# Cross attention and a quantized feed-forward layer on one core: loops of units replaced by an unrolled order with feed-forward in quads of tiles

## Chip, core and metric

The kernel runs on one core of one Trainium2 chip. The metric is the device time of one execution in microseconds. The core has five engines with an instruction queue each: TensorE (PE, matrix products and transposes, results in PSUM), VectorE (DVE), ScalarE (ACT), GpSimd (POOL) and SyncE (SP), which here issues loads and stores. They meet only through semaphores, and each takes its own queue in order.

## The reference

x is 2 x 1024 x 256, the context 2 x 77 x 192, all in float32. With a plain layer normalization `ln` (no gamma, eps 1e-5):

```
q = ln(x) @ Wq;  k = ctx @ Wk;  v = ctx @ Wv            # 8 heads of 64
x = x + softmax(q k^T / 8) v @ Wo + bo
r = ln(x)                                               # the feed-forward block gets ln(x)
h = ln(r) * gamma + beta                                # and normalizes it again
w = (int - 128) * scale                                 # groups of 128 rows
x = x + r + 0.5 * (silu(h @ w1 + b1) @ w2 + b2)         # 256 -> 1024 -> 256
```

## The kernel before

**Algebra.** The 2048 rows of x are 16 tiles of 128. Wq and K are multiplied once into M = Wq K^T (256 x 616 per batch, 616 = 8 heads x 77 keys), V and Wo into VW (616 x 256 per batch, padded to five chunks of 128 rows). A tile's scores are then xn @ M, and its attention output is probs @ VW. The output bias bo is one row more of VW, written by a product of a one-hot row (`bias_hot`, L862), and a column of ones stands in `probs` for it. For accuracy each float32 operand of the big products is split into a high part of type float32r and a low part (value minus high), and three products high*high, high*low, low*high are made. ScalarE copies the high part out of PSUM, VectorE subtracts for the low part; for y both are in SBUF and GpSimd subtracts (`lower_y`, L340).

**Order.** Work goes in units `a` of two tiles (UT = 2, eight units). For a unit: normalize x (`normalize_x`, VectorE, L523), transpose it (4 transposes, L749), split it; scores (`scores`, L755, 24 products of 308 columns); subtract the row maximum (`shift_scores`, L559); exponential (`exponentials`, L411); sums and reciprocals (`invert_sums`, L570); multiply (`normalize` on GpSimd, L312); transpose the probabilities (10 transposes, L768); attention output (30 products of 256 columns, L777); add to x and take statistics (`add_attention`, L592); reciprocal root on GpSimd (`rsqrt2`, L320); `make_hn` (L607) makes the doubly normalized rows for the feed-forward block and `make_ln` (L613) the singly normalized ones, which GpSimd adds to x along with b2/2 (`residual`, L331). Then h is transposed, multiplied by gamma and split (`h_hi` L421, `h_lo` L581); fc1 in four groups of two hidden chunks (`fc1_pair`, L788, 48 products of 256 columns per unit, two banks `hid`); silu and high part (`hidden`, L438); fc2 for each tile (24 products of 256 columns, L803); the finished tile is stored by SP. beta enters as w1^T beta, made by 32 products of two columns (L946) and added to b1.

**Preparation.** Weights come in as integers and scales. ScalarE subtracts 128 (L462, L483), GpSimd multiplies by the scale (L309, L358), ScalarE makes the high part (L473, L488), GpSimd the low one (L351, L365).

**What sets the order.** The order of each engine is written out by hand: a first stretch for preparation and unit 0, then `step(1, first=True)`, hardware loops over units 2 to 6, and `step(LAST, last=True)`. In a step TensorE does scores of unit a, second tile of fc2 of unit a-2 with the h transposes in its midst, fc1 of unit a-1 with the probability transposes of a between its halves, attention of a, transposes of x for a+1, first tile of fc2 of a-1 (L927 to L973). ScalarE's table holds either the exponential or silu; a one-element silu (`table_probe`, L495) asks for the silu table ahead of time; the table is changed twice per unit.

## Time and profile before

| | |
|---|---|
| three runs | 212.34 us median (211.09 to 214.21) |
| profiled execution | 213.01 us in its own time, span 211.2 us |
| mean granted TensorE clock | 0.968 of full |
| busy: PE, DVE, ACT, POOL | 93%, 69%, 52%, 55% of the span |
| transfers | 10.65 MB, nearly all reads ended by 27 us |

Engine rows give busy time; a matrix product is pipelined, so the length of one in the timeline is longer than the distance to the next, and counts divided into the length of a stretch are the pace. The chain of waits goes back from the last instruction of the span to what released it, again and again; its pieces are shown in order of time.

### The profile page before, as it was taken

What the parts mean: (1) busy time and instruction counts of PE and PEld (TensorE: products, weight loads), DVE (VectorE), ACT (ScalarE), POOL (GpSimd) and SP (SyncE); (2) the same over time, 40 slices, a digit from 0 to 9 for tenths busy, and PEclk for the clock granted to TensorE, in tenths of its full rate; (3) what the DMA queues carried; (4) which work ended last, traced back from release to release, by engine and by line L of the source; (5) the groups of instructions that cost most, each with busy time, mean ns of one, the idle gap of its engine ahead of it and who ended that gap; (6) DMA issues with size and microseconds to landing.
All of it is one profiled execution on the core that took longest, in us unless ns stands there. A gap on an engine that the chain in (4) does not pass through costs nothing.

```text
span 211.2 us, 4222 instructions
## 1 busy us (share of the span) xinstructions
PE 197.5 (93%) x1505; PEld 192.7 (91%) x1505; DVE 146.2 (69%) x286; ACT 110.6 (52%) x195; POOL 115.7 (55%) x111
## 2 busy tenths in 40 slices
PE   6999974985999999999999999999999999998995
PEld 5998764975999989999999999999999999997994
DVE  0497999788698598478757865995599469345351
ACT  2046572452295279517951794288348735850470
POOL 7034891894296848464756475557447724825400
PEclk9999998896599999999999999999999999999999
DMA  5999900000000000000000000000000000000101
GB/s 181 330 401 384 294 3 0 3 0 0 0 0 3 28 0 28 0 25 0 25 0 27 1 25 3 25 25 0 0 25 25 0 2 25 25 3 0 50 3 50
DMA packets 7707, 10.65 MB, mean 50 GB/s; under 512 B 488, under 2 KB 6415, under 8 KB 7567
## 3 DMA queue, kind: packets, MB, share of 16 engines
q1 hardware_dynamic: 7047, 9.69, 13.4%
q10 hardware_dynamic: 648, 0.79, 1.2%
q8 instruction: 8, 0.13, 0.3%
q14 instruction: 4, 0.03, 0.0%
HBM read 8.38 MB, written 2.10 MB: 50 GB/s over the span
## 4 chain that ended last, share of the span: by engine, by line
PE 79%; DVE 13%; POOL 3%; DMA 2%; issue 2%; ACT 1%; DVEq 0%; POOLq 0%
PE hid L799 23%; PE tok L814 14%; PE tok L785 14%; PE work L765 9%; PE work L751 4%; PE work L773 4%; PE tok L990 3%; DVE xn L526 3%; DVE hn L604 3%; PE hid L946 2%; DMA ctx_sb<-in_ctx 2%; DVE probs L566 2%; DVE vw_lo L547 1%; PE tok L831 1%; PE hid L831 1%
## 5 line engine op out<-in xcount | busy, mean ns | idle before, releaser
L345 POOL TENSOR_TENSOR y_lo<-q_sb,y_hi 128x512 fp32r<-128x512 f32 x28 | 36.3, 1299 | 9.2 <-ACT y_hi L450 7.6
L799 PE MATMUL hid<-hT_hi,w_hi 128*128 128x256 f32 x128 | 37.9, 296 | 0.3 <-DVE hT_lo L585 0.3
L799 PE MATMUL hid<-hT_lo,w_hi 128*128 128x256 f32 x128 | 36.5, 285 | 0.0
L799 PE MATMUL hid<-hT_hi,w_lo 128*128 128x256 f32 x128 | 36.4, 285 | 0.0
L317 POOL TENSOR_TENSOR probs<-probs,rsum 128x616 f32<-128x616 f32 x16 | 19.2, 1220 | 25.5 <-DVE rsum L576 25.5
L446 ACT ACTIVATE q_sb<-hid,b_eff 128x256 f32<-128x256 f32 x64 | 26.7, 470 | 11.0 <-PE hid L799 11.0
L414 ACT ACTIVATE probs<-probs 128x616 f32<-128x616 f32 x16 | 11.5, 720 | 31.2 <-DVE probs L566 31.2
L814 PE MATMUL tok<-w_hi,y_hi 128*128 128x256 f32 x96 | 27.7, 289 | 0.0
L814 PE MATMUL tok<-w_lo,y_hi 128*128 128x256 f32 x96 | 26.7, 278 | 0.0
L814 PE MATMUL tok<-w_hi,y_lo 128*128 128x256 f32 x96 | 26.7, 278 | 0.0
L799 PEld LDWEIGHTS hid<-hT_hi,w_hi 128*128 128x128 f32 x128 | 24.9, 194 | 0.7 <-DVE hT_lo L585 0.5
L799 PEld LDWEIGHTS hid<-hT_lo,w_hi 128*128 128x128 f32 x128 | 24.9, 195 | 0.0
L799 PEld LDWEIGHTS hid<-hT_hi,w_lo 128*128 128x128 f32 x128 | 24.8, 193 | 0.0
L785 PE MATMUL tok<-vw_hi,pT_hi 128*128 128x256 f32 x80 | 23.3, 291 | 0.0
L785 PE MATMUL tok<-vw_lo,pT_hi 128*128 128x256 f32 x80 | 23.0, 287 | 0.0
L785 PE MATMUL tok<-vw_hi,pT_lo 128*128 128x256 f32 x80 | 23.0, 287 | 0.0
L526 DVE TENSOR_SCALAR xn<-x_sb,mv,rstd 128x256 f32 (+1 forms) x16 | 21.7, 1399 | 0.0
L450 ACT ACTIVATE y_hi<-q_sb 128x512 fp32r<-128x512 f32 x32 | 20.2, 632 | 1.0
L765 PE MATMUL work<-m_hi,xT_hi 128*128 128x308 f32 x64 | 19.6, 306 | 0.0
L765 PE MATMUL work<-m_lo,xT_hi 128*128 128x308 f32 x64 | 19.5, 304 | 0.0
L765 PE MATMUL work<-m_hi,xT_lo 128*128 128x308 f32 x64 | 19.5, 304 | 0.0
L597 DVE TENSOR_TENSOR x_sb<-tok,x_sb 128x256 f32 (+1 forms) x16 | 6.8, 423 | 16.9 <-PE tok L785 16.9
(131 smaller groups left out, 528.4 us busy)
## 6 DMA issues: line engine op xcount, KB each, us to landing
q_sb<-in_L_ffn_fc_q SPq DMA_DIRECT2D x2, 1024.0 KB, 12.0
...
```

What stands on the lines that cost most here:

```text
L317: nc.gpsimd.tensor_tensor(p, p, rsum[:, j, :].unsqueeze(2).to_broadcast([P, HEADS, J]), ALU.mult).then_inc(norm_done, 1)
L345: nc.gpsimd.tensor_tensor(y_lo[:, two, :], y[:, two, :], f32(y_hi[:, two, :]), ALU.subtract).then_inc(y_lo_done, 1)
L414: nc.scalar.activation(probs[:, j, 0:HJ], probs[:, j, 0:HJ], ACT.Exp).then_inc(exp_done, 1)
L446: last = nc.scalar.activation(y[:, m, :], hid[p % 2][:, q * W:(q + 1) * W], ACT.Silu, bias=b1_eff[:, m:m + 1])
L450: nc.scalar.activation(y_hi[:, 2 * p:2 * p + 2, :], y[:, 2 * p:2 * p + 2, :], ACT.Copy).then_inc(y_hi_done, 1)
L526: ins = nc.vector.tensor_scalar(xn[:, j, :], x_sb[:, bass.ds(t, 1), :], mv1[:, bass.ds(t, 1), 0], rstd1[:, bass.ds(t, 1)], ALU.subtract, A ...
L751: ins = nc.tensor.transpose(work[slot][:, c * W + j * P:c * W + (j + 1) * P], src[:, j, c * P:(c + 1) * P], ident[:, :])
L765: ins = mm(o, xt[:, c, j * P:(j + 1) * P], m[:, b, c, h, :], start=n == 0, stop=n == len(steps) - 1)
L773: ins = nc.tensor.transpose(work[PROB_SLOT[j]][:, m * P:(m + 1) * P], probs[:, j, m * P:(m + 1) * P], ident[:, :])
L785: ins = mm(tok[j][:, 0:D], p[:, j, m, :], v[:, b * JC + m, :], start=n == 0, stop=n == len(steps) - 1)
L799: ins = mm(hid[p % 2][:, q * W:(q + 1) * W], w[:, c, m * P:(m + 1) * P], h[:, c, :], start=n == 0, stop=n == len(steps) - 1)
L814: ins = mm(tok[j][:, 0:D], s[:, m, j * P:(j + 1) * P], w[:, m, :], start=n == 0, stop=n == 3 * M - 1)
```

## The change

Nothing is in a hardware loop any more: every engine's instructions are written out for its units. Algebra and order both change.

- x is transposed raw. Wq^T is multiplied by 256 and has its row sum subtracted (`sum_wq` on VectorE, `center_wq` on ScalarE), which centers x; 1/256 and 1/8 stand in M's scale, and the reciprocal deviation of the row is the scale of the exponential. `normalize_x` goes.
- The output bias is split and copied by SP into the bias row of the values' last chunk, in place of the one-hot product.
- gamma, beta and b1 come by strided transfers of four bytes an element (1,536 elements) in place of three contiguous ones and a transpose. gamma and beta are applied on ScalarE in PSUM, so the 32 beta products go.
- The first residual is x * (1 + rstd) - mean * rstd on ScalarE (`residual`), b2/2 on GpSimd (`add_b2`). `make_ln` goes; three small GpSimd instructions for scale and shift come (in `rsqrt2`).
- Dequantization is one VectorE instruction per half weight.
- Feed-forward goes in quads f of four tiles (NF = 4). The first and the last quad do fc1 in halves of 256 columns, as before, with h of the second unit transposed after the first four groups; the two middle quads do fc1 with 512 columns: 48 products a quad. y has four slots of 512 columns. The two fc1 banks H0 and H1 also take the transposes of x and h; T0 and T1 take attention output and fc2.

The new orders and the functions that they call, where they are new (GpSimd, ScalarE, VectorE, TensorE; `halves(f)` is true for f = 0 and 3, NA = 8 units):

```diff
-ins = nc.vector.tensor_scalar(xn[:, j, :], x_sb[:, bass.ds(t, 1), :], mv1[:, bass.ds(t, 1), 0],
-ins = mm(o, bias_hot[0:1, :], bo_sb[0:1, :], start=False, stop=True)
-ins = mm(r[:, 2 * m:2 * m + 2], w[:, c, m * P:(m + 1) * P], beta_parts[:, c, :],
...
+            pool.wait_ge(rstd2_done, a + 1)
+            nc.gpsimd.tensor_scalar(res_scale[:, o, :], rstd2[:, o, 0, :], 1.0, None, ALU.add).then_inc(shift_done, 1)
+            nc.gpsimd.tensor_scalar(neg_rstd2[:, o, :], rstd2[:, o, 0, :], -1.0, None, ALU.mult).then_inc(neg_rstd_done, 1)
+            pool.wait_ge(neg_rstd_done, a + 1)
+            nc.gpsimd.tensor_tensor(res_shift[:, o, :], mv2[:, o, :, 0], neg_rstd2[:, o, :], ALU.mult).then_inc(shift_done, 1)
...
+        rsqrt1(0)
+        pool.wait_ge(b2_in, 16)
+        nc.gpsimd.tensor_scalar(b2_half[:, :], b2_half[:, :], 0.5, None, ALU.mult).then_inc(b2_done, 1)
+        rsqrt1(1)
+        normalize(0, 0)
+        normalize(0, 1)
+        lower_w1(0)
+        rsqrt2(0)
+        lower_w1(1)
+        normalize(1, 0)
+        normalize(1, 1)
+        pool.wait_ge(b2_done, 1)
+        add_b2(0)
+        rsqrt1(2)
+        lower_w2(0)
+        rsqrt2(1)
+        lower_w2(1)
+        for f in range(NF):
+            a = UT * f + 2
+            if a < NA:
+                normalize(a, 0)
+                normalize(a, 1)
+            lower_y(f, 0)
+            lower_y(f, 1)
+            add_b2(a - 1)
+            for n in range(2, M):
+                lower_y(f, n)
+            if f == 0:
+                rsqrt1(3)
+            if a < NA:
+                rsqrt2(a)
+                normalize(a + 1, 0)
+                normalize(a + 1, 1)
+                add_b2(a)
+                rsqrt2(a + 1)
...
+        def center_wq(n):
+            r = wait_filled(act, f"WQ{n}")
+            act.wait_ge(neg_sum_done, n + 1)
+            for q in range(2):
+                k = 2 * n + q
+                ins = nc.scalar.activation(wqT[:, k, :], r[:, q * D:(q + 1) * D], ACT.Identity,
+                                           bias=neg_sum[:, k:k + 1], scale=float(D))
+            ins.then_inc(freed[place[f"WQ{n}"][0]], 1)
...
+        def exponential(a, j):
+            t = a * UT + j
+            act.wait_ge(freed[f"S{j}"], 2 * a + 1)
+            if a in (0, 1, 2, 4) and j == 0:
+                act.wait_ge(rstd1_done, x_group_of(a) + 1)
+            nc.scalar.activation(probs[:, j, 0:HJ], probs[:, j, 0:HJ], ACT.Exp, scale=rstd1[:, t:t + 1]).then_inc(exp_done, 1)
...
+        def h_hi(a):
+            r = wait_filled(act, f"HT{a}")
+            for c in range(C):
+                ins = nc.scalar.activation(r[:, c * W:(c + 1) * W], r[:, c * W:(c + 1) * W], ACT.Identity,
+                                           bias=beta_sb[:, c:c + 1], scale=gamma_sb[:, c:c + 1])
+            ins.then_inc(h_done, 1)
+            act.wait_ge(h_done, a + 1)
+            cols = slice((a % 2) * W, (a % 2 + 1) * W)
+            nc.scalar.activation(hT_hi[:, :, cols], r[:, :].rearrange("p (c n) -> p c n", c=C), ACT.Copy).then_inc(h_hi_done, 1)
+        def residual(a):
+            act.wait_ge(shift_done, 2 * a + 2)
+            act.wait_ge(hn_done, a * UT + UT)
+            for j in range(UT):
+                t, o = a * UT + j, a % 2
+                nc.scalar.activation(x_sb[:, t, :], x_sb[:, t, :], ACT.Identity, bias=res_shift[:, o, j:j + 1],
+                                     scale=res_scale[:, o, j:j + 1]).then_inc(res_part, 1)
...
+            else:
+                nc.scalar.activation(y[:, slot, :], r[:, :], ACT.Silu, bias=b1_sb[:, n:n + 1]).then_inc(freed[place[name][0]], 1)
+                wait_freed(act, name)
+                nc.scalar.activation(y_hi[:, n, :], y[:, slot, :], ACT.Copy).then_inc(y_hi_done, 1)
...
+        center_wq(0)
+        center_wq(1)
+        x_hi(0)
+        for n in range(4):
+            m_hi_part(0, n)
+        act.wait_ge(bo_in, 16)
+        nc.scalar.activation(bo_hi[:, :], bo_sb[:, :], ACT.Copy).then_inc(bo_hi_done, 1)
+        vw_hi_part(0, 0)
+        exponential(0, 0)
+        vw_hi_part(0, 1)
+        exponential(0, 1)
+        vw_hi_part(0, 2)
+        x_hi(1)
+        for n in range(4):
+            m_hi_part(1, n)
+        prob_hi(0, 0)
+        prob_hi(0, 1)
+        for c in range(C):
+            act.wait_ge(w1_done, c + 1)
+            nc.scalar.activation(w1_hi[:, c, :], w1_sb[:, c, :], ACT.Copy).then_inc(w1_hi_done, 1)
+        exponential(1, 0)
+        exponential(1, 1)
+        for n in range(3):
+            vw_hi_part(1, n)
+        act.wait_ge(vec_in, 16 * 3)
+        h_hi(0)
+        residual(0)
+        prob_hi(1, 0)
+        prob_hi(1, 1)
+        x_hi(2)
+        for n in range(2):
+            half = slice(n * M // 2, (n + 1) * M // 2)
+            act.wait_ge(w2_done, n + 1)
+            nc.scalar.activation(w2_hi[:, half, :], w2_sb[:, half, :], ACT.Copy).then_inc(w2_hi_done, 1)
+        exponential(2, 0)
+        exponential(2, 1)
+        for f in range(NF):
+            a = UT * f + 2
+            nc.scalar.activation(table_probe[:, :], neg_half[:, 0:1], ACT.Silu)
+            for n in range(4):
+                hidden(f, n)
+            if f in (0, NF - 1):
+                h_hi(a - 1)
+            if f == NF - 1:
+                residual(a - 1)
+            if a < NA:
+                prob_hi(a, 0)
+                prob_hi(a, 1)
+            if f == 0:
+                residual(1)
+            for n in range(4, M):
+                hidden(f, n)
+            if a < NA:
+                nc.scalar.activation(table_probe[:, :], neg_half[:, 0:1], ACT.Exp)
+                x_hi(a + 1)
+                exponential(a + 1, 0)
+                exponential(a + 1, 1)
+                h_hi(a)
+                residual(a)
+                prob_hi(a + 1, 0)
+                prob_hi(a + 1, 1)
+                if a + 2 < NA:
+                    x_hi(a + 2)
+                    exponential(a + 2, 0)
+                    h_hi(a + 1)
+                    exponential(a + 2, 1)
+                    residual(a + 1)
...
+        def dequantize(q_sb, s_sb, rows, done):
+            nc.vector.scalar_tensor_tensor(q_sb[:, rows, :].bitcast(F32), q_sb[:, rows, :], -ZERO_POINT, s_sb[:, rows, :],
+                                           ALU.add, ALU.mult).then_inc(done, 1)
...
+        stats1(0)
+        sum_wq(0)
+        sum_wq(1)
+        dve.wait_ge(vT_zeroed, 1)
+        place_v(0)
+        place_v(1)
+        x_lo(0)
+        for n in range(4):
+            m_lo_part(0, n)
+        dve.wait_ge(bo_hi_done, 1)
+        nc.vector.tensor_tensor(bo_lo[:, :], bo_sb[:, :], f32(bo_hi[:, :]), ALU.subtract).then_inc(bo_split, 1)
+        stats1(1)
+        shift_scores(0, 0)
+        vw_lo_part(0, 0)
+        shift_scores(0, 1)
+        vw_lo_part(0, 1)
+        invert_sums(0, 0)
+        invert_sums(0, 1)
+        vw_lo_part(0, 2)
+        x_lo(1)
+        for n in range(4):
+            m_lo_part(1, n)
+        prob_lo(0, 0)
+        prob_lo(0, 1)
+        dve.wait_ge(q1_in, 16)
+        dve.wait_ge(s1_in, 16 * C)
+        for c in range(C):
+            dequantize(q1_sb, s1_sb, slice(c, c + 1), w1_done)
+        shift_scores(1, 0)
+        shift_scores(1, 1)
+        add_attention(0, 0)
+        invert_sums(1, 0)
+        add_attention(0, 1)
+        invert_sums(1, 1)
+        for n in range(3):
+            vw_lo_part(1, n)
+        make_hn(0)
+        h_lo(0)
+        prob_lo(1, 0)
+        prob_lo(1, 1)
+        stats1(2)
+        x_lo(2)
+        dve.wait_ge(q2_in, 16)
+        dve.wait_ge(s2_in, 16)
+        for n in range(2):
+            dequantize(q2_sb, s2_sb, slice(n * M // 2, (n + 1) * M // 2), w2_done)
+        add_attention(1, 0)
+        shift_scores(2, 0)
+        add_attention(1, 1)
+        shift_scores(2, 1)
+        make_hn(1)
+        invert_sums(2, 0)
+        invert_sums(2, 1)
+        for f in range(NF):
+            a = UT * f + 2
+            if f == 0:
+                h_lo(1)
+                stats1(3)
+            if f == NF - 1:
+                h_lo(a - 1)
+            if a < NA:
+                prob_lo(a, 0)
+                prob_lo(a, 1)
+                x_lo(a + 1)
+                add_attention(a, 0)
+                add_attention(a, 1)
+                shift_scores(a + 1, 0)
+                make_hn(a)
+                shift_scores(a + 1, 1)
+                finish_tile(f, 0)
+                h_lo(a)
+                invert_sums(a + 1, 0)
+                invert_sums(a + 1, 1)
+                finish_tile(f, 1)
+                prob_lo(a + 1, 0)
+                prob_lo(a + 1, 1)
+                finish_tile(f, 2)
+                if a + 2 < NA:
+                    x_lo(a + 2)
+                add_attention(a + 1, 0)
+                add_attention(a + 1, 1)
+                if a + 2 < NA:
+                    shift_scores(a + 2, 0)
+                    make_hn(a + 1)
+                    finish_tile(f, 3)
+                    h_lo(a + 1)
+                    shift_scores(a + 2, 1)
+                    invert_sums(a + 2, 0)
+                    invert_sums(a + 2, 1)
+                else:
+                    make_hn(a + 1)
+                    finish_tile(f, 3)
+            else:
+                for t in range(QT):
+                    finish_tile(f, t)
...
+            else:
+                if n == 0:
+                    wait_freed(pe, f"HT{UT * f}")
+                    wait_freed(pe, f"HT{UT * f + 1}")
+                r = emptied(name)
+                for i, (wt, ht, c) in enumerate(steps):
+                    ins = mm(r[:, :], wt[:, c, n * P:(n + 1) * P], ht[:, c, :], start=i == 0, stop=i == len(steps) - 1)
+            fill(name, ins)
...
+        x_transposes(0)
+        for name in ("K0", "K1", "WQ0", "WQ1"):
+            wait_freed(pe, name)
+        for n in range(4):
+            make_m(0, n)
+        scores(0, 0)
+        scores(0, 1)
+        pe.wait_ge(wo_in, 16)
+        wait_freed(pe, "V0")
+        wait_freed(pe, "V1")
+        for n in range(3):
+            make_vw(0, n)
+        x_transposes(1)
+        for n in range(4):
+            make_m(1, n)
+        pe.wait_ge(probs_ready, 1)
+        prob_transposes(0, 0)
+        prob_transposes(0, 1)
+        scores(1, 0)
+        scores(1, 1)
+        attention_out(0, 0)
+        attention_out(0, 1)
+        for n in range(3):
+            make_vw(1, n)
+        h_transposes(0)
+        prob_transposes(1, 0)
+        prob_transposes(1, 1)
+        x_transposes(2)
+        scores(2, 0)
+        attention_out(1, 0)
+        attention_out(1, 1)
+        scores(2, 1)
+        pe.wait_ge(w1_split, C)
+        for f in range(NF):
+            a = UT * f + 2
+            for n in range(4):
+                fc1(f, n)
+            if f in (0, NF - 1):
+                h_transposes(a - 1)
+            if a < NA:
+                prob_transposes(a, 0)
+                prob_transposes(a, 1)
+            for n in range(4, M):
+                fc1(f, n)
+            if f == 0:
+                pe.wait_ge(w2_split, 2)
+            if a == NA:
+                for t in range(QT):
+                    fc2(f, t)
+                continue
+            x_transposes(a + 1)
+            attention_out(a, 0)
+            attention_out(a, 1)
+            scores(a + 1, 0)
+            scores(a + 1, 1)
+            fc2(f, 0)
+            h_transposes(a)
+            fc2(f, 1)
+            fc2(f, 2, range(4))
+            prob_transposes(a + 1, 0)
+            prob_transposes(a + 1, 1)
+            fc2(f, 2, range(4, M))
+            if a + 2 < NA:
+                x_transposes(a + 2)
+            attention_out(a + 1, 0)
+            attention_out(a + 1, 1)
+            if a + 2 < NA:
+                scores(a + 2, 0)
+                fc2(f, 3)
+                h_transposes(a + 1)
+                scores(a + 2, 1)
+            else:
+                fc2(f, 3)
```

## Rows read from the trace of the kernel before

**Rows 1.** Chain of waits: start us, length us, engine, tile, line, count
```profile
51.27 4.06 PE hid L946 x20
...
141.69 1.09 PE work L773 x10
142.78 2.83 PE hid L799 x24
145.62 3.59 PE tok L785 x30
149.20 0.44 PE work L751 x4
149.64 2.74 PE tok L814 x24
152.38 3.40 PE work L765 x24
...
208.63 0.42 DVE x_sb L625
```

**Rows 2.** Timeline of PE: start, length, operation, count, idle before and releaser
```profile
34.37 0.85 PE L840 MATMUL hid<-kT,wqT 128*128 128x154 f32 x4 [3.75 <-DVE vw_lo L547]
...
50.16 1.12 PE L751 MATMUL work<-ident,hn 128*128 128x128 f32 x4 [3.63 <-DVE hn L604]
```

**Rows 3.** Timeline of DVE and of POOL, 26 to 50 us
```profile
26.63 5.89 DVE L526 TENSOR_SCALAR xn<-x_sb,mv,rstd 128x256 f32<-128x256 f32 x2
...
45.17 4.93 DVE L604 TENSOR_SCALAR hn<-x_sb,mv,rstd 128x256 f32<-128x256 f32 x2
...
27.85 4.52 POOL L351 TENSOR_TENSOR w_lo<-w_sb,w_hi 128x2048 fp32r<-128x2048 f32 x1
...
45.46 4.50 POOL L365 TENSOR_TENSOR w_lo<-w_sb,w_hi 128x2048 fp32r<-128x2048 f32 x1
```

**Rows 4.** Windows: stretch, length, busy of each engine, granted clock, transfers
```profile
34.00:38.00 4.00, 3.63 (x18) 3.40 (x18) 3.57 (x7) 2.11 (x4) 0.00 (x0) 0.62 0.00 0
...
50.00:59.00 9.00, 8.84 (x42) 8.85 (x43) 6.66 (x15) 3.73 (x7) 2.18 (x2) 0.51 0.00 0
```

**Rows 5.** Timeline of PE: transposed vectors, and one bias product
```profile
16.41 0.22 PE L903 MATMUL tok<-ident,vec_rows 12*128 12x12 f32 x1
...
28.16 0.69 PE L862 MATMUL hid<-bo_sb,bias_hot 1*128 1x256 f32 x2
```

**Rows 6.** Timeline of DVE, 150 to 159 us
```profile
150.52 0.69 DVE L557 TENSOR_TENSOR xT_lo<-work,xT_hi 128x512 fp32r<-128x512 f32 x1
...
155.81 0.80 DVE L564 TENSOR_REDUCE smax<-work 128x8 f32<-128x616 f32 x1
156.65 0.80 DVE L566 TENSOR_TENSOR probs<-work,smax 128x616 f32<-128x616 f32 x1
...
158.62 0.78 DVE L573 TENSOR_REDUCE ssum<-probs 128x8 f32<-128x616 f32 x1
```

**Rows 7.** Timeline of ACT, 144 to 160 us
```profile
144.39 0.84 ACT L446 ACTIVATE q_sb<-hid,b_eff 128x256 f32<-128x256 f32 x2
145.26 0.63 ACT L450 ACTIVATE y_hi<-q_sb 128x512 fp32r<-128x512 f32 x1
...
149.68 0.60 ACT L419 ACTIVATE xT_hi<-work 128x512 fp32r<-128x512 f32 x1 [2.40 <-PE work L751]
...
156.96 0.84 ACT L425 ACTIVATE hT_hi<-work,vec_cols 128x256 fp32r<-128x256 f32 x2 [0.45 <-PE work L751]
157.68 0.72 ACT L414 ACTIVATE probs<-probs 128x616 f32<-128x616 f32 x1
158.42 1.28 ACT L495 ACT_TABLE_LOAD   x1
159.72 0.20 ACT L495 ACTIVATE table_probe<-neg_half 128x1 f32<-128x1 f32 x1
```

**Rows 8.** Timeline of POOL, first normalization of probabilities of a unit
```profile
159.72 1.22 POOL L317 TENSOR_TENSOR probs<-probs,rsum 128x616 f32<-128x616 f32 x1 [2.96 <-DVE rsum L576]
```

1000 lines of the change are left out of this document (381 added, 619 removed), and 4 rows, old and new, of the table order.

## The prediction

> **What bounds the kernel now.** I read the chain of waits first: nearly all of it is TensorE, and the reader is to see how short its pieces are once the loop runs [rows 1]. At full clock 24 fc1 products take 2.83 us, ten transposes of probabilities 1.09, 30 products of attention 3.59, four transposes 0.44, 24 products of fc2 2.74, 24 of scores 3.40. A unit of two tiles is 2 x 2.83 + 1.09 + 3.59 + 2 x 0.44 + 2 x 2.74 + 3.40 = 20.1 us with no hole. Then I read the timeline for where TensorE stands still: 3.75 and 3.63 us before the first fc1 [rows 2], each behind a VectorE normalization that took 5.89 or 4.93 us for two instructions while GpSimd split a weight [rows 3]. After each of them the granted clock is far below full: 0.62 and 0.51 as means of two stretches [rows 4], where the two levels are 2.4 and 1.2 GHz. That costs another 3.6 us up to the first fc1 (0.38 x 4.0 + 0.49 of the 5.3 us up to 55.3 is 4.1; less 0.5 for stretches in which nothing was issued). So up to 55.3 us, the end of the beta products in the chain [rows 1], there are 3.75 + 3.63 + 3.6 = 11.0 us of standing or half speed. The bound is TensorE's list of work plus its stops, and a change pays by either.
>
> **The list of work.** Every price is a row at full clock. *Removed:* the 32 products of beta (20 took 4.06 us at the low clock [rows 1], so 32 are 6.5 there and half that, 3.3, at full clock; 0.4 more for pipeline starts: 3.7), the two bias products of the values (each pair of passes 0.69 us long, pipelined behind its neighbours: 1.4) and the transposed vectors (0.22) [rows 5]: 5.3 us. *fc1 512 wide* in the two middle quads: 96 instructions in place of 192. A product of 256 columns takes 2.83/24 = 0.118 us, one of 308 columns 3.40/24 = 0.142. These lie on 1/2.4 ns per column plus 0.011 to 0.013 us; 512 columns so give 0.225, and 96 x (0.236 - 0.225) = 1.1 us is saved. The ends are 0 (cost by the column alone, all of the overhead kept) and 96 x 0.023 = 2.2 us (no overhead at all). The Trainium skill (TensorE: Matmul & The Clock Gate, "Wait — 56ns, not 53.3ns?") gives N/2.4 GHz plus 2.5 ns, by which 512 columns would be 0.216 us and the sum 0.9 us lower; the rows show a larger overhead here. Everything else that TensorE does stays: the same products for scores, attention, fc1 and fc2. Folding x's normalization, the residual on ScalarE and beta on ScalarE take work from VectorE and GpSimd, which run beside TensorE; I cost these at nothing and look at their order instead.
>
> **Up to the first fc1.** The new order puts before it what stood behind it: the third unit's scores (3.40), and the second unit's probability transposes (1.09), attention (3.59) and one set of x transposes (0.44), 8.5 us. The stops I find by following the four orders written in the diff, each engine in its own order, with row durations. The bank and split waits up to unit 0's scores, 1.8 us. The M1 products wait for VectorE, which does two score shifts (1.6 us each [rows 6]), two sums and a split between them: 1.9. Scores of unit 1 wait for the split of transposed probabilities: 0.9, and the VW1.2 product for its bank: 0.9. Then the worst: the rsqrt of unit 0 ends about 42.3 us (two dequantizations and two shifts are ahead of its statistics on VectorE), GpSimd next takes the second half of w1_lo (half of 4.52 [rows 3], 2.3 us), and unit 0's hn is held behind it as it is today. h transposes start at 46.3 and TensorE has stood 3.6 us. normalize(1, .) runs behind the same split. x transposes of unit 2 come at about 49.8; their high part waits on ScalarE for the beta/gamma step, the residual and two probability copies, the low part on VectorE for statistics of four tiles: scores(2, 0) starts at 54.3, 4.5 us after. All from 46.3 to some 58 us runs at 1.2 GHz, if it goes as [rows 4] show after a stop of that length: work of 2.8 us takes twice that. The sum is 1.8 + 1.9 + 0.9 + 0.9 + 3.6 + 4.5 + 2.8 = 16.4, against 11.0 today. The first fc1 starts at 55.3 + 8.5 - 5.3 + 5.4 = 63.9 us; a walk forward from zero gives 63.0, and I take **63.0**. Bounds of this term: 57.6 (stops as today) and 67.
>
> **The work behind it.** Ten score tiles 17.0, 12 attention tiles 21.6, 12 sets of probability transposes 6.5, five of x and seven of h 5.3, fc1 of four units in halves 22.9, two quads 21.6, fc2 of 16 tiles 43.9: 138.8 us.
>
> **The stops behind it.** *Quad start.* scores(a+2, 1) is the last thing before a quad's fc1, and ScalarE's order has that tile's exponential, the residual and the change of table ahead of the first silu. From the end of the scores: shift 156.65 + 0.80 - 155.81 = 1.64 [rows 6], begun 0.45 late because h_lo stands ahead of it; exponential 0.72, two residual activations 0.84, taken from h_hi's row, which is the nearest, table load and probe 1.48 [rows 7], a silu of 512 columns about 0.70 (between 0.60 for a copy of 512 and 0.84 for two silus of 256). Hence the bank comes free at 5.9 us, while two fc1 fills of 1.35 end at 3.15. TensorE waits 2.75, and 0.45 before the first fill. There are only two banks for fc1, so nothing else covers it. *x split.* x_hi(a+1) stands behind all eight hidden groups and a table load of 1.28, then 0.60 and x_lo 0.69: 0.1. *Second unit of a quad.* The sums of a+1 stand behind h_lo(a), which stands behind both exponentials; 158.62 to 159.72 is 1.1 us from sum to normalization, a normalization 1.22 [rows 6, 8], and TensorE has only fc2 tiles 0, 1 and half of 2 to cover: 0.8 + 0.65. So a middle quad loses 4.75 us, and there are two: 9.5. *Quad 0:* start 2.35, then HT1 is issued behind four fc1 groups and the next group waits for it: silu pair 0.84, copy 0.6, h_hi 0.84, its copy 0.6, h_lo 0.69, less the 1.5 us of probability transposes, 2.5; x split 0.35; the probability transposes 1.8: 7.0. *Last quad:* the same HT7 wait without transposes to cover it: 3.2. Together 19.7. Bounds: 8 (if the activations in a row overlap and VectorE runs ahead of my order) and 26.
>
> **Sum.** 63.0 + 138.8 + 19.7, and 2.6 from the last product to the end (today 211.2 - 208.63, [rows 1]): a span of 224.1 us. The profiled execution of before has 213.0 for a span of 211.2, so 225.9 in its own time; it lies 0.7 above the median of the runs shown. I forecast **225 us**, slower by 6%.
>
> **Rule against the change.** VectorE's normalization is seen waiting for GpSimd [rows 3]; no row has a VectorE operation with two inputs in SBUF while GpSimd runs. The new dequantization is one. In my walk GpSimd is idle at both w1 pieces (32 to 34 us) and has only the first half of w2_lo to begin at the second w2 piece, so its price is 0, with 2.3 us (that split) as the other end. The Trainium skill (SBUF — State Buffer, "SBUF: two separate sides") says that such an operation too takes the pair of ports that GpSimd needs, exclusively; by it the sum could be those 2.3 us higher.
>
> **Rivals.**
> *Shorter list wins, faster.* Place: the start of the middle quads and HT1. If hidden's banks come free before TensorE needs them (ScalarE's steps overlapped, or its exponential earlier than I have it), no stops are added, and only the list counts: 211.2 - 5.3 - 1.1 = 204.8 span, 206 us. If the prologue also loses one of today's two holes, 202. It decides once the stops behind the first fc1 stay under 9 us. For it: VectorE loses the xn work that makes today's first hole. Against: the order on ScalarE is written out and in order. Chance 0.12.
> *Half of it, no change.* The prologue keeps today's 11.0 us of stops, the quad stops are as I have them: 225 - 5.4 = 219.6; with a third off the quad stops too, 213. Chance 0.18.
> *As forecast:* 0.55.
> *The clock falls at each stop.* Six stops of 2.3 to 3.2 us; if the clock falls after each as it did after 3.75, at some 1.5 to 2 us each (0.38 x 4.0, [rows 4]) it is 235. For it: the two of today. Against: they are shorter. Chance 0.10.
> *DMA late.* The bias row is now copied by SP into the values behind 1,536 loads of four bytes; attention of unit 0 waits if that comes after 34.5 us. Unknown price, 0 to 5 us: 230. Chance 0.05.
>
> The range of 8 in 10 is 210 to 231: it drops most of the first rival and the clock's. Within 2% (208.1 to 216.6), which a measurement here can tell from no change, 0.17; faster 0.13; slower 0.70.
>
> **What the new profile would show.** First fc1 at 63 us, not 55; a TensorE wait of 2.5 to 3 us at the third fc1 group of each quad, released by a silu, right behind a table load; a wait of 2.5 to 3.2 for h_lo at the fifth group of quads 0 and 3; 512 wide products 0.225 us apart; a hole of 3 to 4 us ended by hn near 46 us and one of 4 to 5 us ended by x_lo near 54. If waits ahead of fc1 behind the silu are under 1 us, the forecast is wrong by its largest term; if the first fc1 is before 58 us, by the second.

## The result: slower by 10%, more than forecast

The changed kernel takes 234.61 us (median of 10 runs, 231.46 to 237.55) against 211.7 us (10 runs, 210.89 to 214.21) before: a ratio of 1.101 with an interval of 1.095 to 1.108. Executions of one kernel differ by some 3%, with the granted clock, and the ratios are of the faster ones of each kernel; the kernel before has its fastest only in later jobs, at 206 to 209 us and a clock of 0.975, where the changed kernel stands at 1.129 (`after3`, below). The forecast was 225 us, with a range of 210 to 231. The direction and most places of the stops were right, the size was not. The profiled execution took 234.04 us for a span of 232.2; the walk had 224.1, so 8.1 us are to be found.

The page of the changed kernel. The third line counts the granted clock in tenths of full speed:

```profile
span 232.2 us, 3508 instructions
...
PE 195.9 (84%) x1374; PEld 183.8 (79%) x1374; DVE 117.2 (50%) x238; ACT 115.2 (50%) x199; POOL 106.0 (46%) x128
...
PEclk9999999975997999999988999999999999998899
```

The `...` in the views marks lines left out. TensorE's clock is low in four places, where before it was low only ahead of the first fc1 [rows 4]. Its stops follow, from the timeline of TensorE (start, length, operation; the idle time before it and what ended that stand in brackets):

```profile
45.69 1.11 PE L741 MATMUL H<-ident,hn 128*128 128x128 f32 x4 [3.97 <-DVE hn L582]
...
54.53 0.60 PE L785 MATMUL scores<-m_hi,xT_hi 128*128 128x308 f32 x1 [5.09 <-DVE xT_lo L545]
...
68.67 0.38 PE L819 MATMUL H<-hT_hi,w_hi 128*128 128x256 f32 x1 [2.06 <-ACT y L421]
...
77.13 0.38 PE L819 MATMUL H<-hT_hi,w_hi 128*128 128x256 f32 x1 [2.31 <-DVE hT_lo L589]
...
99.03 0.77 PE L791 MATMUL scores<-ident,probs 128*128 128x128 f32 x5 [0.44 <-POOL probs L269]
...
113.87 0.47 PE L827 MATMUL H<-hT_hi,w_hi 128*128 128x512 f32 x1 [0.79 <-DVE hT_lo L589]
...
119.29 0.50 PE L827 MATMUL H<-hT_hi,w_hi 128*128 128x512 f32 x1 [2.38 <-ACT y L428]
...
166.67 0.50 PE L827 MATMUL H<-hT_hi,w_hi 128*128 128x512 f32 x1 [2.37 <-ACT y L428]
...
211.43 0.38 PE L819 MATMUL H<-hT_hi,w_hi 128*128 128x256 f32 x1 [3.48 <-DVE hT_lo L589]
```

Where two long stops stood ahead of the first fc1 [rows 2] there are again two: hn's with its old cause, and a new one for the low part of x. Behind it are five of 2.06 us and more where before none was over 1.02. The pieces of the chain that answer to [rows 1] (start, length, engine, tile, line, count):

```profile
102.82 3.60 PE T L805 x30
...
108.12 2.83 PE T L842 x24
...
110.95 0.45 PE H L741 x4
...
119.29 4.39 PE H L827 x12
123.67 1.33 PE scores L791 x10
125.00 5.62 PE H L827 x24
...
134.88 3.63 PE scores L785 x24
```

At full clock 24 products of 512 columns take 5.62 us, 0.234 each, twice what a product of 256 takes. The row of 119.29 is 12 such products, 2.81 us at that price, most of them at half speed. The windows just behind it and behind its twin of the next quad, at 166.67 (stretch, length, busy time of each engine, granted clock, transfers):

```profile
120.00:124.00 4.00, 4.00 (x14) 3.09 (x13) 0.00 (x0) 2.72 (x5) 4.00 (x4) 0.58 0.00 0
...
168.00:172.00 4.00, 4.00 (x24) 3.41 (x23) 0.26 (x1) 3.93 (x7) 4.00 (x4) 1.00 0.02 4
```

**An account of the whole span.** For each profiled execution I add up the idle times of TensorE's timeline, and take what the low clock costs as (1 - mean granted clock) x span. What is left is work at full speed. The third term counts low clock inside a stop too, 0.8 us of it before and 1.2 in the changed kernel. Each row of the table is one execution.

| kernel | span | stops (2 us and over) | clock | low clock costs | left |
|---|---|---|---|---|---|
| before | 211.2 | 11.1 (7.4) | 0.968 | 6.8 | 193.3 |
| changed | 232.2 | 33.8 (21.7) | 0.956 | 10.2 | 188.2 |
| v2, below | 207.4 | 16.6 (0) | 1.000 | 0 | 190.8 |
| v4, below | 203.0 | 11.9 (2.1) | 0.990 | 2.0 | 189.1 |

Between the executions of the first two rows the list of work did get 5.1 us shorter. None of the executions of the kernel before at 206 to 209 us was profiled, so how much of the 5.1 would be left beside one of them is open. Stops took back 22.7, and the clock 3.4 net: it lost 5.2 in the prologue (the stretch ahead of the first fc1) instead of 6.8, and 5.0 behind the first fc1, in three falls of 1.7, where before it lost nothing.

### The profile page after: what moved, and what is told of

Same layout as the page of the kernel before. It is cut to its first block, busy times and chain, and to the rows that moved or that the text cites. A ratio compares the mean times of both kernels' runs of the same rounds, so it can differ in the third digit from the quotient of the medians.

```text
span 232.2 us, 3508 instructions
## 1 busy us (share of the span) xinstructions
PE 195.9 (84%) x1374; PEld 183.8 (79%) x1374; DVE 117.2 (50%) x238; ACT 115.2 (50%) x199; POOL 106.0 (46%) x128
## 4 chain that ended last, share of the span: by engine, by line
PE 58%; ACT 18%; DVE 16%; issue 3%; POOL 3%; POOLq 0%; ACTq 0%; DVEq 0%
PE T L842 14%; PE scores L785 11%; PE H L819 8%; PE H L827 8%; PE T L805 7%; ACT H L397 3%; POOL probs L269 3%; ACT y L421 2%; PE scores L791 2%; PE H L741 2%; DVE hT_lo L589 2%; ACT hT_hi L402 2%; DVE probs L553 2%; ACT L485 2%; ACT L470 2%
## 5 line engine op out<-in xcount | busy, mean ns | idle before, releaser
L842 PE MATMUL T<-w_hi,y_hi 128*128 128x256 f32 x128 | 36.1, 282 | 0.0
L842 PE MATMUL T<-w_hi,y_lo 128*128 128x256 f32 x128 | 35.7, 279 | 0.0
L842 PE MATMUL T<-w_lo,y_hi 128*128 128x256 f32 x128 | 35.6, 278 | 0.0
L842 PEld LDWEIGHTS T<-w_lo,y_hi 128*128 128x128 f32 x128 | 24.1, 188 | 0.0
L842 PEld LDWEIGHTS T<-w_hi,y_hi 128*128 128x128 f32 x128 | 24.0, 188 | 0.0
L842 PEld LDWEIGHTS T<-w_hi,y_lo 128*128 128x128 f32 x128 | 24.0, 188 | 0.0
L805 PE MATMUL T<-vw_hi,pT_hi 128*128 128x256 f32 x80 | 23.3, 291 | 0.0
L805 PE MATMUL T<-vw_hi,pT_lo 128*128 128x256 f32 x80 | 22.8, 285 | 0.0
L805 PE MATMUL T<-vw_lo,pT_hi 128*128 128x256 f32 x80 | 22.8, 285 | 0.0
L303 POOL TENSOR_TENSOR y_lo<-y,y_hi 128x512 fp32r<-128x512 f32 x16 | 20.6, 1294 | 4.8 <-ACT y_hi L430 4.1
L300 POOL TENSOR_TENSOR y_lo<-y,y_hi 128x512 fp32r<-128x512 f32 x16 | 20.3, 1290 | 3.4 <-ACT y_hi L425 3.2
L819 PEld LDWEIGHTS H<-hT_hi,w_hi 128*128 128x128 f32 x64 | 13.7, 214 | 8.5 <-DVE hT_lo L589 6.3
## 6 DMA issues: line engine op xcount, KB each, us to landing
x_sb<-in_x SPq DMA_DIRECT2D x1, 1024.0 KB, 11.1
```

The lines of the kernel that those rows point to most:

```text
L300: nc.gpsimd.tensor_tensor(y_lo[:, two, cols], y[:, slot, :].rearrange("p (q c) -> p q c", q=2), f32(y_hi[:, two, cols]), ALU.subtract).the ...
L303: nc.gpsimd.tensor_tensor(y_lo[:, n, :], y[:, slot, :], f32(y_hi[:, n, :]), ALU.subtract).then_inc(y_lo_done, 1)
L805: ins = mm(r[:, 0:D], p[:, j, m, :], v[:, b * JC + m, :], start=n == 0, stop=n == len(steps) - 1)
L819: ins = mm(r[:, q * W:(q + 1) * W], wt[:, c, m * P:(m + 1) * P], ht[:, c, h * W:(h + 1) * W], start=i == 0, stop=i == len(steps) - 1)
L842: ins = mm(o, yt[:, m, t * P:(t + 1) * P], wt[:, m, :], start=m == 0 and i == 0, stop=m == M - 1 and i == 2)
```

## The experiments

`e_resid`, `e_fill2`, `e_halves` and `e_pool` change one thing of the changed kernel, `e_quads` and `e_prol` the order of one stretch, `v1` to `v4` more; `after2` and `after3` are the changed kernel once more. The ratios are to the kernel before, on the same chip. The code cuts show the moves that matter most.

**The residual moved.** Its two activations go from ahead of the table load to behind the second silu of the quad:

```diff
                     for n in range(4):
                         hidden(f, n)
+                        if n == 1 and 0 < f < NF - 1:
+                            residual(a - 1)
...
                             exponential(a + 2, 1)
-                            residual(a + 1)
```

> The changed kernel with the second unit's residual on ScalarE moved from before the change of table to after the second silu group, in the two middle quads. Theory A (the stop at the third fc1 group is ScalarE's chain exponential, residual, table, silu): the stop of 2.38 us shrinks by the two residual activations, 1.1, to 1.3, twice: 2.2 us faster; and up to 1.7 more if the granted clock then no longer falls in the first middle quad. Rival (the stop is set by VectorE's shift or by fc1 itself): no change.

Measured: 231.43 us, 1.114 (1.105 to 1.123), span 229.6. The changed kernel did not run beside it; in a later job on the same chip it is at 1.129 (1.112 to 1.145), and the intervals overlap, so the stops show the effect and the total alone does not. The timeline of TensorE, and then a window:

```profile
118.27 0.50 PE L828 MATMUL H<-hT_hi,w_hi 128*128 128x512 f32 x1 [1.39 <-ACT y L428]
```

```profile
120.00:124.00 4.00, 4.00 (x24) 3.40 (x23) 0.00 (x0) 3.94 (x8) 4.00 (x5) 1.00 0.00 0
```

Each of the two stops is 1.0 us shorter, close to the residual's own 1.08, and behind stops of 1.39 and 1.40 us the clock stays up in both quads. So the path is the one the forecast named: scores, shift, exponential, residual, table, silu.

**TensorE kept busy.** Products of the identity that nobody reads are put into the long waits behind the first fc1. They shorten no wait and lengthen the work:

```diff
+                def idle_work(count, f):
+                    wait_freed(pe, "AO1.0" if f == 0 else f"AO{UT * f + 1}.1")
+                    for _ in range(count):
+                        mm(ps["T0"][:, 384:512], ident[:, :], ident[:, :], start=True, stop=True)
...
                     for n in range(4):
+                        if n == 2 and f < NF - 1:
+                            idle_work(9, f)
                         fc1(f, n)
...
+                    if f in (0, NF - 1):
+                        idle_work(9 if f == 0 else 12, f)
```

> The changed kernel with products of the identity with itself (128 columns, float32) put on TensorE in its stops behind the first fc1, into columns of a bank that nothing uses then: nine (1.9 us at full clock) ahead of the third fc1 group of quads 0 to 2 and the fifth of quad 0, twelve ahead of the fifth of quad 3. Theory A (the granted clock falls because TensorE stands 2.1 to 3.5 us there; 1.4 + 1.7 + 1.7 us were lost behind the first fc1): granted clock 1.00 from 66 us on, 4 to 5 us faster than the changed kernel. Rival (it falls for another reason, or the added products delay what waits): no change or up to 2 us slower.

> The changed kernel unaltered, as the common measure of this group: 232 to 236 us, ratio to the kernel before 1.10 to 1.13, with the stops where they were (2.4 us ahead of the third fc1 group of quads 1 and 2, 3.5 us in quad 3). All theories expect the same, except that the stretches at low clock behind those stops may lie elsewhere than in the first profile.

Measured in one job: `e_fill2` 230.04 us (229.45 to 230.74), 1.109 (1.099 to 1.119); the changed kernel beside it 236.92 us (234.19 to 238.69). Of its four executions the two that a ratio would be taken from have 234.19 and 235.31, 4.7 us over `e_fill2`. The place of the stop of 119.29 in `e_fill2`: the timeline (each unread product stands as two rows, so 18 are nine), the window, and the line of the granted clock on its page.

```profile
116.61 2.17 PE L724 MATMUL T<-ident 128*128 128x128 f32 x18
119.15 0.50 PE L832 MATMUL H<-hT_hi,w_hi 128*128 128x512 f32 x1 [0.37 <-ACT y L428]
```

```profile
120.00:124.00 4.00, 4.00 (x24) 3.42 (x23) 0.00 (x0) 3.90 (x7) 4.00 (x4) 1.00 0.01 4
```

```profile
PEclk9999999857699999999999999999999999999999
```

The bank comes free when it did (fc1 goes on at 119.15 instead of 119.29), yet the span of the profile is 4.6 us shorter. The whole difference is the clock: in the second profile of the changed kernel it cost 11.9 us of a span of 233.5 (0.949), here 7.1 of 228.9 (0.969), and none of that between 64 us and the last product. Behind the first fc1 that is 6.8 us less; the prologue, which the edit does not touch, cost 1.7 more. This is the run that settles what the clock costs behind the stops.

The second profile of the changed kernel has the same stops, but the clock fell in the other quad of the two (stops of 2.37 us at 119.62 and at 165.48):

```profile
120.00:124.00 4.00, 4.00 (x24) 3.42 (x23) 0.00 (x0) 3.90 (x8) 3.69 (x3) 1.00 0.00 0
...
168.00:172.00 4.00, 4.00 (x21) 3.31 (x21) 0.00 (x0) 3.14 (x6) 3.59 (x4) 0.82 0.02 4
```

So one stop of this length may or may not cost the clock: no fall, or one of 1.7 us. The five profiles that keep both stops of 2.37 or 2.38 us have one fall (the three of the changed kernel) or two (`e_pool`, `e_prol`). Ahead of the first fc1 the third profile of the changed kernel (`after3`) has a fall that the first two do not have. Its timeline and window, and then the same row in the first profile:

```profile
28.13 2.38 PE L758 MATMUL H<-kT,wqT 128*128 128x154 f32 x8 [1.34 <-DVE vw_lo L539]
```

```profile
28.00:32.00 4.00, 3.87 (x18) 3.81 (x18) 2.40 (x6) 1.25 (x3) 1.36 (x2) 0.57 0.02 4
```

```profile
26.98 1.39 PE L758 MATMUL H<-kT,wqT 128*128 128x154 f32 x8 [1.34 <-DVE vw_lo L539]
```

Behind the same stops of 0.43 and 1.34 us the clock is 0.57 there and 1.00 here; `e_halves` and `e_quads` have that fall too. Part of the spread between executions is so made ahead of any long stop; why it falls there in some and not in others is open.

**All quads in halves.** fc1 has no 512 wide product any more:

```diff
-        quads_in_halves = (0, NF - 1)
+        quads_in_halves = tuple(range(NF))
```

> The changed kernel with fc1 of the two middle quads in halves of 256 columns too (192 products in place of 96 of 512). Theory A (a product's price at full clock is per column: the changed kernel shows 0.234 us for 512 columns and 0.118 for 256, ratio 1.99): TensorE's list is the same, time within 1 us of the changed kernel. Theory B (the forecast's: a fixed 0.011 us per product, or less): 512 wide saves 1.1 us or more, so this is 1 to 2 us slower. Both: the stops at the quads stay, within 0.3 us each.

Measured: 239.65 us, 1.154 (1.144 to 1.164), span 238.9, clock 0.929. The timeline, and two windows:

```profile
121.87 0.58 PE L819 MATMUL H<-hT_hi,w_hi 128*128 128x256 f32 x1 [3.62 <-ACT y L421]
```

```profile
120.00:124.00 4.00, 2.13 (x10) 2.13 (x11) 0.00 (x0) 3.79 (x8) 2.49 (x3) 0.54 0.00 0
124.00:128.00 4.00, 4.00 (x24) 4.00 (x24) 0.00 (x0) 2.10 (x5) 3.71 (x3) 0.60 0.00 0
```

Both theories expected the stops within 0.3 us of where they were, and that failed: those of the two quads go from 0.79 + 2.38 to 3.62 in one piece (ScalarE's silu pair takes 0.82 where one silu of 512 takes 0.67), and the low clock costs 17.0 us, 6.8 more than in the first profile of the changed kernel, 1.7 of it in the fall ahead of 32 us. The total so can't be read for the widths; the account can: 238.9 - 34.5 of stops - 17.0 leaves 187.4 us of work, against 188.2, 188.7 and 189.3 in the three profiles of the changed kernel. The narrow products do not lengthen the list, as theory A has it. What the 512 wide quads gave is in ScalarE's time and in stops that are split.

**GpSimd's order.** The second half of w1's low part, `lower_w1(1)`, goes ahead of `rsqrt2(0)`, so that hn of unit 0 does not run beside it:

```diff
+                lower_w1(1)
                 rsqrt2(0)
-                lower_w1(1)
                 normalize(1, 0)
                 normalize(1, 1)
```

> The changed kernel with GpSimd's second half of w1_lo moved ahead of the rsqrt of unit 0. Theory A (hn of unit 0 is held by that split, as in the kernel before): hn takes 0.75 us instead of 3.05, the hole before the h transposes falls from 3.97 to about 1.7, the probabilities of unit 1 come 1 to 2 us earlier, scores(2, 0) starts near 52 in place of 54.5; 2 to 4 us faster with the clock. Rival (ScalarE and VectorE order set scores(2, 0) anyway: h step, residual, two copies, four tiles of statistics): only the first hole moves, under 1 us.

Measured: 234.59 us, 1.131 (1.123 to 1.139), span 233.0. The prologue is better, the end is not. The stop for hn in the timeline, and a late window:

```profile
44.59 0.66 PE L741 MATMUL H<-ident,hn 128*128 128x128 f32 x4 [2.84 <-DVE hn L582]
```

```profile
210.00:220.00 10.00, 9.46 (x58) 9.46 (x59) 0.49 (x1) 5.93 (x14) 7.05 (x6) 0.68 0.00 0
```

The hole is 1.1 us shorter, not the 2.3 expected: hn takes 1.99 us for its pair instead of 3.12, and not 0.75, for GpSimd now normalizes unit 1's probabilities beside it (2.44 us from 41.94). The third fill of quad 0 starts 2.3 us earlier (66.35 for 68.67), but the low clock costs 13.7 us in this execution, and the ratio is that of the changed kernel in the later job (1.129): the 2 to 4 us that theory A expected did not come. A gain of two microseconds is inside what the clock gives and takes while the long stops stand.

**The quads put in order.** The residual as above, the sums of probabilities first on VectorE, and both scores and the h transposes earlier:

```diff
                         scores(a + 2, 0)
-                        fc2(f, 3)
-                        h_transposes(a + 1)
                         scores(a + 2, 1)
+                        fc2(f, 3, range(3))
+                        h_transposes(a + 1)
+                        fc2(f, 3, range(3, M))
```

> The changed kernel with three moves of order in the quads alone: residual behind the second silu group, scores(a+2, 1) ahead of fc2(f, 3) with the h transposes behind its third chunk, and the sums of a+1 ahead of h_lo(a) on VectorE. Theory A (these stops are made by the order on ScalarE and VectorE): the start stop of quads 1 and 2 goes from 0.79 + 2.38 to about 0.6, the two waits of 0.44 and 0.41 for the probabilities go in all three loops: 2 x 2.6 + 3 x 0.85 = 7.7 us faster, and 1.7 more where the clock no longer falls. Rival (the engines are simply full there): at most 2 us.

Measured: 223.9 us (222.34 to 227.2), 1.078 (1.066 to 1.089). A middle quad has a stop of 0.72 and one of 0.23 left, of 4.25 in all. Beside the changed kernel of the same job it is 13.0 us less by the medians, 10.9 by the executions that the ratios are taken from (223.8 and 234.75). Profile against profile it is 8.1 us of span, with 7.1 of stops less (32.9 to 25.8), near the 7.7 expected; the low clock costs 11.9 us in both. It stays full from quad 1 to the end of quad 2 here, but fell ahead of the first fc1, at 28 us. The other executions are faster than the profiled one at clocks of 0.954 to 0.968 against 0.947, but they have no trace, so the rest of the gain is put down to the clock without being shown.

```profile
PEclk9999969988599799999999999999999999995999
```

**The prologue put in order.** w2's split leaves the stretch ahead of the first fc1, unit 2's scores come ahead of the out projection of unit 1, unit 2's sums of probabilities come ahead of unit 1's hn, and both halves of w1's low part and unit 1's normalization ahead of `rsqrt2(0)`:

```diff
-                h_transposes(0)
-                prob_transposes(1, 0)
-                prob_transposes(1, 1)
                 x_transposes(2)
+                prob_transposes(1, 0)
+                prob_transposes(1, 1)
                 scores(2, 0)
+                scores(2, 1)
                 attention_out(1, 0)
+                h_transposes(0)
                 attention_out(1, 1)
-                scores(2, 1)
```

> The changed kernel with the order of v1 ahead of the first fc1 alone (w2's split moved into the first quad, scores(2) ahead of the out projection of pair 1, the probabilities' sums earlier); the quads as the change has them. 'Stops and clock' expects the first fc1 9 us earlier (54.8 instead of 63.7), of which some 2.5 to 4 us come back in quad 0, where w2's split now stops TensorE: 226 to 229 us. 'The quads hold the loss' (the rival of equal shares would give 223 or less, since v1 without any of it in the quads took 213) expects 230 or more.

> The changed kernel again, beside v2 and e_prol on the same chip: 233 to 237 us, 1.10 to 1.13 of the kernel before, if the differences between these runs are to be read as the edits' own.

Measured: `e_prol` 226.11 us, 1.084 (1.079 to 1.089), as expected; beside it the changed kernel 235.63 us, 1.129 (1.112 to 1.145). The first scores of unit 2 stand at 45.80 instead of the 54.53 of the first profile, behind a stop of 1.11. Of those 8.7 us some come back as one stop of 2.62 at 74.12, where w2's split now ends late. The clock is 1.00 behind this stop, the longest that left it up.

**Both, and what then still stopped it.** `v1` is the two together, with the banks of the second h transposes of quads 0 and 3 apart from fc1's.

> The changed kernel with the order mended everywhere that a stop was seen: the moves of the quads; HT1 and HT7 in a T bank, HT7 issued after the second fc1 group; before the first fc1, both w1_lo halves ahead of rsqrt2(0), x transposes and split of unit 2 ahead of the h step, both its score tiles ahead of attention of unit 1, and w2's dequantization behind it. Theory A (the change lost by its order, not by its algebra): scores(2, 0) near 45 us in place of 54.5, first fc1 at 53 in place of 63.7, quads as above, 3.5 us less in quad 3, some 25 us in all with the clock: 203 to 210 us, faster than the kernel before. Rival (the folded algebra and quads cost engine time that the stops merely hid): 218 or more.

Measured: 213.22 us (211.24 to 213.34), 1.026 (1.013 to 1.038), between theory A's 210 and the rival's 218. Why it was not less: TensorE's timeline at the x transposes of quad 0, the window behind, and then the rows of VectorE and of GpSimd that held each other (a pair of normalizations takes 2 x 1.22 in [rows 8]):

```profile
74.81 0.66 PE L737 MATMUL H<-ident,x_sb 128*128 128x128 f32 x4 [2.40 <-POOL w_lo L307]
```

```profile
76.00:80.00 4.00, 4.00 (x24) 4.00 (x24) 1.73 (x4) 0.15 (x1) 3.92 (x4) 0.64 0.00 0
```

```profile
59.41 3.37 DVE L596 SCALAR_TENSOR_TENSOR q_sb<-q_sb,s_sb 128x1024 f32<-128x1024 int32 x2
```

```profile
59.51 4.35 POOL L263 TENSOR_TENSOR probs<-probs,rsum 128x616 f32<-128x616 f32 x2
```

`v2` moves w2's wait to the product that reads it, w2's high part behind the eighth silu, unit 2's normalization ahead of the quad, h's first transposes up, and x's high part ahead of the change of table in every quad:

```diff
-                    if f == 0:
-                        pe.wait_ge(w2_split, 2)
...
-                    fc2(f, 0)
+                    if f == 0:
+                        pe.wait_ge(w2_split, 1)
+                    fc2(f, 0, range(4))
+                    if f == 0:
+                        pe.wait_ge(w2_split, 2)
+                    fc2(f, 0, range(4, M))
```

> Every stop of the eight-tile schedule that the trace of v1 still shows is taken off: the two w2_hi copies of ScalarE go behind the eighth y (stop of 1.86 us at 69.36), the wait for w2's low halves goes from ahead of x's transposes to ahead of the first product that reads them (stop of 2.40 us at 74.81, and 1.6 us of lower clock behind it), the first quad's probabilities are normalized before the quad (stops of 1.39 and 0.29), h's first transposes go two steps up (0.69). The theory 'the price of the change is its stops and the clock that falls behind them' expects 211.5 - 1.9 - 2.4 - 1.6 - 1.7 - 0.7 = 203.2 us of span, 205 us in all, 0.98 to 0.99 of the kernel before, with a granted clock of 1.00. The rival 'the rewrite's operations are dearer in themselves (ScalarE's scale and bias, the 512 wide products), and the stops only show it' expects the waits to come back at other places: 210 us or more, slower than before still.

Measured: 208.5 us (12 runs), 0.999 (0.995 to 1.003), clock 1.00 throughout and, behind the first product, no stop over 1.35 us. Its span is 24.8 us shorter than the changed kernel's: 17.2 of stops and 10.2 of clock less, 2.6 of other time more. Of the 8.3 us that the theory wanted from `v1`, 4.1 came: the stops went from 19.1 to 16.6 and not to 12.4, since new ones came up behind the old (1.35 at h_lo, 0.65 at w2's split, 0.77 at hn). The rival's 210 or more did not come either.

`v3` fills the prologue's holes and takes residuals and bias additions out of quad 0:

```diff
                 prob_transposes(0, 0)
+                make_vw(1, 0)
                 prob_transposes(0, 1)
+                make_vw(1, 1)
                 scores(1, 0)
                 scores(1, 1)
+                x_transposes(2)
                 attention_out(0, 0)
+                make_vw(1, 2)
+                prob_transposes(1, 0)
                 attention_out(0, 1)
-                for n in range(3):
-                    make_vw(1, n)
-                x_transposes(2)
-                prob_transposes(1, 0)
```

> v2 with the stops that its trace still shows attacked: out-projection products of the second batch's values between the two halves of pair 0's and pair 1's transposes (stops of 1.11, 0.16, 1.02 and 1.11 us between 31 and 47 us; one of them may come back as a wait for pair 1's probabilities), both residuals and both bias additions of the first quad taken out from ahead of its y's on ScalarE and GpSimd (stops of 0.79, 1.35, 0.55 in fc1 and 0.30, 0.65, 0.77, 0.27 in fc2), h's transposes a step earlier (0.72 twice). 'Stops set the time' expects 4 to 6 us less span than v2's 207.4, so 202 to 203.5 and 203.5 to 205 us in all, 0.96 to 0.98 of the kernel before. 'ScalarE's dearer operations set the first quad' expects its stops to stay as they are, and 206 us or more.

Measured: 208.71 us, 1.000 (0.998 to 1.001). TensorE reached the probabilities of unit 1 before GpSimd had normalized them, and stops of 1.11, 0.16, 1.02 and 1.11 us became one. The timeline, and the window behind it:

```profile
42.58 0.99 PE L797 MATMUL scores<-ident,probs 128*128 128x128 f32 x5 [3.54 <-POOL probs L263]
```

```profile
44.00:48.00 4.00, 4.00 (x25) 4.00 (x25) 1.87 (x5) 1.07 (x2) 0.51 (x2) 0.70 0.01 1
```

In `v2` the small stops lie in and around the same window, and the clock stays up:

```profile
44.00:48.00 4.00, 2.89 (x24) 2.65 (x22) 2.93 (x6) 1.79 (x3) 0.86 (x4) 1.00 0.01 1
```

`v4` has `v3`'s quads, keeps one of its fillers in the prologue, and puts GpSimd's first bias addition behind the variance for h:

```diff
                 prob_transposes(0, 0)
-                make_vw(1, 0)
                 prob_transposes(0, 1)
-                make_vw(1, 1)
+                make_vw(1, 0)
                 scores(1, 0)
                 scores(1, 1)
-                x_transposes(2)
                 attention_out(0, 0)
-                make_vw(1, 2)
-                prob_transposes(1, 0)
                 attention_out(0, 1)
+                make_vw(1, 1)
+                make_vw(1, 2)
+                x_transposes(2)
+                prob_transposes(1, 0)
```

> v3's quads behind v2's order ahead of the first fc1, with one group of the second batch's value products in the hole behind pair 0's transposes, and GpSimd's first bias addition behind the variance it needs for h. v3 gained 3 us in the quads and lost them to one stop of 3.54 us at 42.58 (the probabilities of pair 1), with the clock at the lower level for part of 40 to 50 us. 'Stops and the clock behind the long ones' expects both gone: a span of 202 to 204 us, clock 1.00, 203.5 to 206 us in all, 0.97 to 0.985 of the kernel before. The rival 'DVE and GpSimd set the time ahead of the first fc1 whatever TensorE's order' expects the same 46 to 47 us at the first scores of pair 2 and at most 2 us off v2.

Measured: 205.36 us (204.63 to 207.91), 0.990 (0.987 to 0.994): the first version that beats both kernels, the one before by 1.0%, a little less than theory A's 0.985 and with the clock not at 1.00. Of the 4.4 us of span less than in `v2` 0.8 are there at the first scores of unit 2 (45.79 for 46.55), the rest comes behind them. One stop of 2.06 us at 42.02 is left (timeline), and the clock is low behind it (window):

```profile
42.02 1.04 PE L748 MATMUL H<-ident,x_sb 128*128 128x128 f32 x4 [2.06 <-DVE vw_lo L543]
```

```profile
44.00:48.00 4.00, 3.42 (x23) 3.01 (x21) 3.30 (x8) 1.41 (x2) 2.09 (x1) 0.81 0.00 0
```

## Why the prediction was wrong in size

**First fc1 at 63.0: right, in part by luck.** It came at 63.68. The hn stop was forecast at 46.3 after 3.6 us and came at 45.69 after 3.97; scores(2, 0) at 54.3, and came at 54.53. But the stops up to there are 14.7 us (without the first 1.51) for the 13.6 of the sum, and the low clock costs 5.2, of which 1.2 falls into stops, for the 2.8 that the sum has. So 2.3 us more were lost than the sum has and the first fc1 came only 0.7 late: the work in between was priced some 1.6 us too high, in a term that no run separates. The hn row, VectorE held by GpSimd's split, is the one of [rows 3] again. VectorE's timeline, then GpSimd's:

```profile
42.52 3.12 DVE L582 TENSOR_SCALAR hn<-x_sb,mv,rstd 128x256 f32<-128x256 f32 x2
```

```profile
41.92 2.34 POOL L308 TENSOR_TENSOR w_lo<-q_sb,w_hi 128x1024 fp32r<-128x1024 f32 x1
```

**Stops behind it, 19.7: a little too many.** 17.6 us in the timeline. The start of a middle quad is 0.79 + 2.38 for 0.45 + 2.75, and the probabilities of its second unit 0.44 + 0.41 for 0.8 + 0.65. ScalarE's rows of the quad start:

```profile
115.35 0.81 ACT L388 ACTIVATE probs<-probs,rstd 128x616 f32<-128x616 f32 x1 [2.30 <-DVE probs L553]
116.06 1.08 ACT L409 ACTIVATE x_sb<-x_sb,res_shift,res_scale 128x256 f32<-128x256 f32 x2
117.16 1.28 ACT L470 ACT_TABLE_LOAD   x1
...
118.56 0.67 ACT L428 ACTIVATE y<-H,vec 128x512 f32<-128x512 f32 x1
```

The exponential with a scale for each row is 0.81 instead of 0.72 and the residual pair 1.08 instead of the 0.84 of [rows 7]. The longer stop at h_lo of the last quad (3.48 for 3.2) is of that kind: gamma and beta take 0.99 there. The other way, the waits for the probabilities were walked too long: 1.45 for 0.85 in a middle quad, 1.8 for 0.85 in quad 0. The HT1 term is also added up wrongly: its five rows are 3.57, less 1.5 is 2.1 and not 2.5 (the ten transposes are 1.09 in [rows 1], which gives 2.5), and 3.57 without them and not 3.2; measured are 2.31 and 3.48.

**The step that failed: the clock behind the first fc1.** The forecast charged the low clock only ahead of the first fc1 and nothing behind it; a fall at each stop was a rival with a chance of 0.10 and the price of 235 us, turned down because the stops "are shorter". The runs show falls after stops of 2.06, 2.38 and 3.48 us in one profile of the changed kernel and 2.12, 2.37 and 3.48 in the next, and 5.0 and 6.8 us of cost. They also show it is not after each: 2.31 and the second 2.37 left the clock up in the first profile, and 2.62 in `e_prol`. Behind the first fc1 no stop of 1.86 us (`v1`) or less lowered it in any profile; ahead of it a fall behind 0.43 and 1.34 us is seen in three profiles, as shown above. `e_fill2`, which fills the stops and changes nothing else, shows by itself that standing still is what costs it.

**fc1 512 wide: no saving.** Forecast 0.225 us and 1.1 us saved; measured 5.62/24 = 0.234, the upper end of the price. At 256 columns the same profile has 0.118 and at 308 columns 0.142: the time is proportional to the columns. The Trainium skill (TensorE: Matmul & The Clock Gate, "Wait — 56ns, not 53.3ns?") has N/2.4 GHz plus 2.5 ns, by which 512 would be 0.216; these traces do not agree, with 0.234. Its cost in the sum is 96 x 0.009 = 0.9 us.

**fc2 at 2.74 for 24: too cheap.** In 12 of the 16 tiles of the changed kernel 24 take 2.83 like fc1's in [rows 1], and in the last quad 96 take 10.89, 2.72 for 24. That is 12 x 0.09 = 1.1 us, less 0.1. The chain before has both prices too. Why the same products run at 0.114 in some stretches and 0.118 in others stays open; no run was made for it.

**Sum:** 0.7 (prologue) + 5.0 (clock) + 0.9 + 1.0 - 2.1 (stops) = 5.5 of the 8.1 us. So the second term that failed is the work behind the first fc1: 166.0 us pass from there to the last product, less 17.6 of stops and 5.0 of clock that is 143.4, for 138.8 in the forecast, and 1.9 of these 4.6 have their row above. For the other 2.7 there is an estimate: behind a stop a piece of the chain is longer than the same work without one, 3.63 for 3.40 us (scores), 3.06 for 2.81 (fc1, 512 wide), 0.77 for 0.55 (transposes of probabilities). That is about 0.23 each, 3.7 for the 16 stops, enough for it; the walk priced a stop at its length alone. No run tests this. The profiled execution lies 0.6 us under the median of the runs.

**The rule weighed.** The price of the new dequantization was set at 0, since GpSimd had little to do beside it. In the changed kernel both of its pairs do take 2.35 us. In `v2` it runs beside GpSimd's split of y, and both are held: 3.93 us, and 7.03 for four splits that take 5.00 in `v1`. VectorE in the changed kernel, then VectorE and GpSimd in `v2`:

```profile
54.30 2.35 DVE L600 SCALAR_TENSOR_TENSOR q_sb<-q_sb,s_sb 128x1024 f32<-128x1024 int32 x2
```

```profile
69.27 3.93 DVE L599 SCALAR_TENSOR_TENSOR q_sb<-q_sb,s_sb 128x1024 f32<-128x1024 int32 x2
```

```profile
68.57 7.03 POOL L294 TENSOR_TENSOR y_lo<-y,y_hi 128x512 fp32r<-128x512 f32 x4
```

By the Trainium skill (SBUF — State Buffer, "SBUF: two separate sides") a VectorE operation with two inputs in SBUF takes the ports that GpSimd needs; these traces agree.

**The rivals.** *Shorter list wins* wanted stops under 9 us behind the first fc1; 17.6 came. *Half of it* wanted today's 11.0 us of loss ahead of it; 14.7 of stops and 5.2 of clock came. *DMA late* did not happen: attention of unit 0 follows unit 1's scores at 34.21 with no wait. *The clock falls at each stop* has the right mechanism, and its price of 235 us is met by luck: it wanted six falls and some 10 us, there were three and 5.0, and the rest of the way is dearer work. With the clock alone put right the forecast would be 230 us, inside its range. The range ended at 231 because this rival's chance, 0.10, was left outside.
